# Mode transposes, taps and three context convolutions issued among the field groups

**Trace summary.** How to read it: one execution, slowest core, us unless ns; L and a number is a source line. 1 busy time by engine, 2 the same in 40 slices (tenths; PEclk the granted TensorE clock), 3 DMA queues, 4 the chain that set the end, 5 groups by cost and what they waited for, 6 DMA issues and landing times. The chain is left out here.

```text
span 1267.5 us, 11447 instructions
## 1 busy us (share of the span) xinstructions
PE 753.8 (59%) x4423; PEld 356.2 (28%) x4423; DVE 851.1 (67%) x1090; ACT 597.0 (47%) x530; POOL 45.7 (4%) x37
## 2 busy tenths in 40 slices
PE   6666845053535344464984984344636435789998
PEld 3354334010111111113332333314334332322222
DVE  5675075999999999975556446877576766443323
ACT  3563455799999999961411121222322311213322
POOL 0000000000000000000000001021021200000000
PEclk9877868566778686776896796666767666578779
DMA  7299169200000000002003017373835201000000
GB/s 258 52 340 372 49 226 364 109 1 0 1 0 0 1 0 1 0 2 48 1 0 133 1 50 233 151 232 134 265 132 200 65 0 18 1 0 9 0 9 17
DMA packets 66468, 110.02 MB, mean 87 GB/s; under 512 B 23344, under 2 KB 57904, under 8 KB 60664
## 3 DMA queue, kind: packets, MB, share of 16 engines
q1 hardware_dynamic: 66424, 109.44, 25.7%
HBM read 74.41 MB, written 35.01 MB: 86 GB/s over the span
## 5 line engine op out<-in xcount | busy, mean ns | idle before, releaser
L831 PE MATMUL ps<-big 128*32 128x128 f32 (+11 forms) x1456 | 379.2, 545 | 75.6 <-POOL big L529 57.9
L831 PE MATMUL ps<-big,amp 128*64 128x512 f32 x512 | 144.1, 727 | 206.6 <-DVE big L1533 206.6
L831 PEld LDWEIGHTS ps<-big 128*32 128x32 f32 (+8 forms) x1456 | 143.3, 181 | 299.0 <-issue 242.8
L656 ACT ACTIVATE big<-xq,lnw,prm 128x1024 f32<-128x1024 f32 x128 | 146.7, 1229 | 0.3
L1533 DVE TENSOR_TENSOR big<-big 128x4096 f32<-128x4096 f32 x32 | 140.2, 4419 | 6.4 <-ACT big L656 6.3
L831 PEld LDWEIGHTS ps<-big,amp 128*64 128x64 f32 x512 | 42.9, 169 | 305.2 <-DVE big L1533 193.6
L663 ACT ACTIVATE big<-big,cst 128x8192 f32<-128x8192 f32 x16 | 114.0, 7126 | 16.6 <-DVE big L1523 16.5
L1920 DVE TENSOR_TENSOR big<-big,ps 128x512 f32<-128x512 f32 x64 | 43.8, 688 | 84.7 <-ACT big L804 84.3
L804 ACT ACTIVATE big<-ps,big 128x512 f32<-128x512 f32 x64 | 44.0, 687 | 114.7 <-PE ps L831 114.7
L1520 DVE TENSOR_SCALAR big<-xd,prm 128x1024 int32<-128x1024 f32 x128 | 94.0, 809 | 0.6
L1523 DVE TENSOR_SCALAR big<-big 128x8192 int32<-128x8192 int32 x16 | 70.8, 4427 | 0.6
(11 more groups left out here) (316 smaller groups left out, 987.5 us busy)
## 6 DMA issues: line engine op xcount, KB each, us to landing
mode_tables_t<-big SPq DMA_DIRECT2D x16, 1024.0 KB, 5.3
big<-mode_tables_t SPq DMA_DIRECT2D x4, 4096.0 KB, 13.2
big<-mode_tables SPq DMA_DIRECT2D x4, 4096.0 KB, 12.6
big<-taps SPq DMA_DIRECT2D x4, 4096.0 KB, 26.3
pos<-rates_and_turns SPq DMA_DIRECT2D x16, 512.0 KB, 7.3
big<-rates_and_turns SPq DMA_DIRECT2D x4, 2048.0 KB, 12.5
mode_tables<-xd SPq DMA_DIRECT2D x8, 1024.0 KB, 8.7
mode_tables<-xq SPq DMA_DIRECT2D x8, 1024.0 KB, 14.2
```

The costliest lines, as they stand in the source:

```text
L656: ins = A(eb[p][:, j, sc], xq[:, p, j], ACT.Exp, scale=prm[:, b, st + j, 9 + sc:10 + sc], bias=lsw[:, sc:sc + 1])
L831: return pe.matmul(out, lhsT, rhs, start=start, stop=stop)
```

**Timings so far.**

| | before |
|---|---|
| time of the profiled execution | 1269.3 us |
| its span | 1267.5 us |
| granted TensorE clock, mean | 0.741 of full speed |
| busy: TensorE / VectorE / ScalarE | 753.8 / 851.1 / 597.0 us |
| 72 to 234 us: TensorE / VectorE / ScalarE busy | 92.02 / 89.02 / 80.15 of 162 us |
| 234 to 549 us: TensorE / VectorE / ScalarE busy | 131.74 / 312.26 / 297.75 of 315 us |
| DMA, 72 to 234 us | 72% of 16 engines, 269 GB/s |

**Reference program.**

```python
# field (L0_attn input): B=4 batches, S=P=1024, 4 scales, D=64
amps = emb[byte_sequence]                       # gathered rows
h = gelu(conv1d(onehot, w1, b1, 3)); h = gelu(conv1d(h, w2, b2, 2))
ctx = sigmoid(conv1d(h, w3, b3, 1))[:, 0, :]
amps = amps * ctx[:, :, None]
xd = continuous_positions[:, None, :] - center[..., None]
for s in range(4):
    z = xd / (abs_w * multiscale_widths[s] + 1e-5)[..., None]
    basis_total += exp(-0.5*z*z) * cos(phase + 2*pi*z) * (amp_scale * scale_weights[s]**2)
field = einsum('bsp,bsd->bpd', basis_total, amps)
# then attention, a mixture, four S4 layers and a second mixture; of an S4 layer:
vand = exp(dtA[:, :, None] * arange(L))         # tables over time, used four layers later
K = 2 * real(einsum('hn,hnl->hl', Cd, vand))    # taps
```

**Modification.** In the prelude only tables are made and stored; the phase of the sine part is made by ScalarE, and rates come as one row spread by TensorE instead of by a broadcast DMA. In the field, each stored unit of eight channels is loaded again into one buffer (`vb`), transposed, copied into one buffer (`pb`), stored and turned into taps. Of the two units of a group ScalarE copies the first and VectorE the second. Context convolutions of batches 1 to 3 run in the field; `xd` and `xq` have one buffer instead of two.

```diff
+            for m in range(16):
+                v_store(m)
...
+            def v_load(e):
+                sp.wait_ge(s["v_ps"], e) if e else None
+                load(vb.rearrange("p h n -> p (h n)"), v_dram[e // 8][:, 1024 * (e % 8):1024 * (e % 8) + 1024], s["vb_in"])
+
+            def p_store(e):
+                sp.wait_ge(s["p_out"], e + 1)
+                load(p_dram[e // 8][:, 1024 * (e % 8):1024 * (e % 8) + 1024], pb.rearrange("p h t -> p (h t)"), s["p_stored"])
...
+            for e in range(32):
+                b = (e - 4) // 8 + 1
+                if e % 8 == 4 and b < B:
+                    if b + 1 < B:
+                        load_bytes(b + 1)
+                    context(b)
...
+                if e + 1 < 32:
+                    v_load(e + 1)
+                p_store(e)
+                if e % 2 and e >= 3:
+                    k_store((e - 3) // 2)
...
+            def sine_phase(m):
...
+                A(vci[m % VR][:, :, 1], tch[m % 4], ACT.Identity, scale=tcol, bias=hcol).then_inc(s["aph_ready"], 1)
+
+            def decay(m):
+                act.wait_ge(s["rb_ps"], m + 1)
...
+            def square_of(g):
+                act.wait_ge(s["xd_ready"], g + 1)
+                if g:
+                    act.wait_ge(par["e_done"][(g - 1) % 2], 2 * ((g - 1) // 2 + 1))
+                A(xq, xd, ACT.Square).then_inc(s["xq_ready"], 1)
...
+            def modes_out(e):
...
+                act.wait_ge(s["v_ps"], e + 1)
+                act.wait_ge(s["taps_ps"], e)
+                if e:
+                    act.wait_ge(s["p_stored"], 16 * e)
+                A(pb.rearrange("p h t -> p (h t)"), ps[:, 4:6, :].rearrange("p a b -> p (a b)"), ACT.Copy).then_inc(s["p_out"], 1)
...
             for g in range(FIELD_GROUPS):
-                (gauss if g % 2 == 0 else wave)(g)
-                (wave if g % 2 == 0 else gauss)(g)
+                b = g // 4 + 1
+                square_of(g)
+                if g % 2 == 0:
+                    gauss(g)
+                    modes_out(2 * g - 2)
+                    if g % 4 == 2 and b < B:
+                        second_gelu(b)
+                    wave(g)
+                else:
+                    if g % 4 == 3 and b < B:
+                        context_out(b)
+                    wave(g)
+                    modes_out(2 * g - 2)
+                    if g % 4 == 1 and b < B:
+                        first_gelu(b)
+                    gauss(g)
+                    if g % 4 == 3 and b < B:
+                        context_exp(b)
...
+                modes(2 * g)
+                taps(2 * g - 1)
+                taps(2 * g)
+                modes(2 * g + 1)
...
+            def modes_out(e):
+                v.wait_ge(s["v_ps"], e + 1)
+                v.wait_ge(s["taps_ps"], e)
+                v.wait_ge(s["p_stored"], 16 * e)
+                TC(pb.rearrange("p h t -> p (h t)"), ps[:, 4:6, :].rearrange("p a b -> p (a b)")).then_inc(s["p_out"], 1)
+
             front(0)
             for g in range(1, FIELD_GROUPS):
                 front(g)
+                if g == 1:
+                    weights(0)
+                if g >= 2:
+                    taps_out(g - 2)
+                if g % 4 == 0 and g // 4 + 1 < B:
+                    one_hot(g // 4 + 1)
                 product(g - 1)
+                modes_out(2 * g - 1)
...
+            taps_out(FIELD_GROUPS - 2)
             product(FIELD_GROUPS - 1)
+            modes_out(2 * FIELD_GROUPS - 1)
+            taps_out(FIELD_GROUPS - 1)
```

More of the change, by code:

```diff
@@ L35 @@
 CHUNKS = 4
+VR, EXR = 6, 8
 HCH = D // CHUNKS
@@ L116, in tower_kernel @@
         w2r = cut(o, 640, parts=64); o += 640
[L117 to L122, removed]
+        xp = [cut(o + L * k, L, dt=I32) for k in range(2)]
+        ohp = [cut(o + L * k, L) for k in range(2)]; o += 2 * L
+        el = cut(o, 68); o += 68
         ldt = cut(o, 2); o += 2
         dtc = cut(o, 2); o += 2
[L125 to L135, removed]
         zk = cut(o, P, parts=64); o += P
-        skip = cut(o, NL, 16); o += NL * 16
         assert o <= 32768, o
+        xd = work[:, 0:2048].rearrange("p (j l) -> p j l", j=2)
+        xq = work[:, 2048:4096].rearrange("p (j l) -> p j l", j=2)
+        oh, xb = work[:, 4096:5128], work[:, 4096:5128].bitcast(I32)
+        h2 = oh[0:64, 2:1028]
+        h1 = work[:, 5128:6156]
+        w1t = work[:, 6156:6668].rearrange("p (k o) -> p k o", k=4)
+        w2t = work[:, 6668:6988].rearrange("p (k o) -> p k o", k=5)
+        w3t = work[0:64, 6988:6991]
+        b1c, b2c = work[:, 6992:6993], work[:, 6993:6994]
+        kst = work[:, 8032:9056].rearrange("p (k g t) -> p k g t", k=2, t=P)
+        vb = pos[:, 2, :].rearrange("p (h n) -> p h n", n=P)
+        pb = pos[:, 3, :].rearrange("p (h t) -> p h t", t=P)
         eb = [cut(0, 2, SC, L), cut(8192, 2, SC, L)]
@@ L373, in _ @@
                          row[64 * r:64 * r + 64, 5 + k], s["rates_stored"])
-            load(w3t, a["L0_tok_w3"].rearrange("o c k -> c (o k)"), s["w_in"])
[L375 to L387, removed]
+            load(el[64:128, 0:D], a["L0_tok_emb"], s["x_in"])
+            load(el[64:128, D:68], a["L0_tok_locality_shapes"], s["x_in"])
+            sp.wait_ge(s["rates_stored"], 64)
+            for m in range(2):
+                turn_load(m)
+            for l in range(NL):
+                load(ratr[32 * l:32 * l + 1, :], dram(rate_dram, l * D * N, [[D * N, 1], [1, D * N]]), s["rate_in"])
+            for b in range(B):
+                load(xp[b // 2][64 * (b % 2):64 * (b % 2) + 64], dram(a["x"], b * L, [[0, 64], [1, L]]), s["x_in"])
+            sp.wait_ge(s["mask_ready"], 1)
+            load_bytes(0)
+            for m in range(2, 4):
+                turn_load(m)
+            load(b1c, col(a["L0_tok_b1"], 1), s["w_in"])
+            load(w3t, a["L0_tok_w3"].rearrange("o c k -> c (o k)"), s["w_in"])
+            load(b2c[0:64], col(a["L0_tok_b2"], 1), s["w_in"])
+            load(b2c[64:128], col(a["L0_tok_b2"], 1), s["w_in"])
             load(b3c, dram(a["L0_tok_b3"], 0, [[0, P], [1, 1]]), s["w_in"])
@@ L408, in v_store @@
                 sp.wait_ge(s["v_ready"], m + 1)
[L409 to L414, removed]
+                load(v_dram[i][:, c * HCH * P:(c + 1) * HCH * P], vch[m % VR].rearrange("p h r n -> p (h r n)"),
+                     v_stored[m % VR])
+            for m in range(4, 7):
+                turn_load(m)
+            for m in range(16):
+                v_store(m)
+                if m + 7 < 16:
+                    turn_load(m + 7)
+                if m == 3:
+                    for l in range(NL):
+                        load(k_dram[l][:, 0:P], zk, s["zk_stored"])
+                if m == 9:
+                    context(0)
+                    load_bytes(1)
+                if m == 13:
+                    sp.wait_ge(s["rb_ps"], 16)
+                    positions(0)
+                    positions(1)
+            def v_load(e):
[4 more added lines that the diff above has]
+                load(p_dram[e // 8][:, 1024 * (e % 8):1024 * (e % 8) + 1024], pb.rearrange("p h t -> p (h t)"), s["p_stored"])
             def k_store(m):
@@ L420, in k_store @@
                     load(dram(k_dram, (i * D + HCH * c + q) * 2 * P + P, [[4 * 2 * P, 1], [4 * 2 * P, 4], [1, P]]),
[L421 to L444, removed]
+                         kst[32 * q:32 * q + 1, m % 2], par["k_stored"][m % 2])
+            for c in range(VR):
+                sp.wait_ge(v_stored[c], 16 * len(range(c, 16, VR)))
+            v_load(0)
+            for e in range(32):
[4 more added lines that the diff above has]
+                    context(b)
+                if e % 8 == 0 and 0 < e < 24:
+                    positions(e // 8 + 1)
+                if e + 1 < 32:
[3 more added lines that the diff above has]
+                    k_store((e - 3) // 2)
             k_store(15)
@@ L448, in _ @@
                 sp.wait_ge(par["field_ps"][j], FIELD_GROUPS // 2)
-            for c in range(CHUNKS):
-                sp.wait_ge(p_stored[c], 16 * NL)
-                sp.wait_ge(v_stored[c], 16 * NL)
+            sp.wait_ge(s["p_stored"], 16 * 32)
             for j in range(2):
-                sp.wait_ge(par["k_stored"][j], 64 * 2 * NL)
+                sp.wait_ge(par["k_stored"][j], 64 * 8)
             sp.wait_ge(s["zk_stored"], 16 * NL)
@@ L583, in context_out @@
                 if b >= 2:
[L584 to L592 removed]
+                    act.wait_ge(s["htr_ps"], b - 1)
@@ L630, in _ @@
-            modes_out(15)
+                A(vch[m % VR], vch[m % VR], ACT.Sin, scale=TWO_PI, bias=n3pi).then_inc(s["sin_done"], 1)
+            act.wait_ge(s["const_in"], 48)
+            for m in range(4):
+                if m < 3:
+                    sine_phase(m)
+                decay(m)
+            for m in range(4):
+                sines(m)
+                if m < 3:
+                    sine_phase(m + 3)
+            act.wait_ge(s["row_dve"], 3)
```

(205 more changed lines are left out.)

326 lines of the change are left out of this document (139 added, 187 removed).

**Forecast.** The prediction took VectorE's gapless work to bound the front of the kernel and the field. A prelude gain of 105 us less 41 work, 32 waits and 8 drain left 24 us less: 1246 us, range 1215 to 1278.

**Outcome.** The edit cost 1.4% of the run time.

The changed kernel takes 1284.53 us (median of 20 runs, 1272.71 to 1298.12) against 1267.05 us for the kernel before (20 runs). The ratio is 1.0144, with a 95% interval of 1.0116 to 1.0171: slower by about 17 us, 1.4%, where 1246 us had been forecast.

A forecast was written before the change was run, and what follows sets the result against it.

The forecast's parts named there:

- The bound before the field: Prelude: VectorE's work, 4.3 us a chunk, 68 us in all, about 105 us with the rest, starts the field near 122 us.
- the forecast gain of 105 us: Prelude: the field begins near 122 us instead of at 227.06 us, as only the tables stay there.
- The field's price: Field: added copies, one-hots and weights 41 us, a new wait 32 us, and a drain of some 8 us.
- 41 us of work: Field: taps and PSUM copies in 16 groups cost 33 us; one-hots and weights make it 41 us.
- 32 us of waits: Field, odd groups: VectorE's copy waits for the store behind ScalarE's wave and copy, about 4 us a pair of groups.
- 8 us of drain: End of field: draining the last copies, taps and stores ahead of the attention weights costs some 8 us.
- The strongest way to the other side: Field stalls take pairs from 41.1 to 54 us, 103 us more with drain; prelude gives 90 us: 1283 us; slower 0.19.

**Why the prediction was wrong.**

**The bound before the field.** The prediction said that VectorE's own work ends the new prelude: 16 chunks at 4.3 us and some 37 us of other work, without gaps, so that the field begins near 122 us instead of 227 us and 105 us are gained. This step failed. The work was sized well (99.6 us of VectorE work were measured against about 105 forecast); what was left out is that VectorE stands idle for 76 of the 176 us, where the forecast allowed some 17 at the beginning: its first phases began at 28.64 us, and it then waited 43.8 us for sine phases that ScalarE makes. The field began at 175.96 us, and the gain was 51.1 us instead of 105.

**The main cause of the slower time.** The turned units moved into the field cost it 63.9 us: without them it lasts 343.5 us instead of 407.4. The prelude that they left shortened by only 51.1 us, because its length comes from a chain in program order through ScalarE, TensorE and VectorE and not from the work of one engine. That could be read before the change: VectorE was busy for 125.9 of the old prelude's 227.06 us (55%), no compute engine for more than 63% of it and the DMA engines for 68%. Two links were shown by taking them away. With TensorE's spreading of the rates left out from the third chunk on, the field started 27.3 us earlier. With the coefficient rows moved into a gap of VectorE, at the same work, it started 15.2 us earlier. With both it started 33.2 us earlier and the kernel took 1246.74 us, a ratio of 0.9767 (0.9693 to 0.9840) to the kernel before; that kernel leaves the spreading out, and its time beside the forecast 1246 us is chance. With the rows moved alone, which leaves nothing out, the kernel took 1266.18 us, a ratio of 0.9969 (0.9919 to 1.0019): no difference from the kernel before that is clear of the scatter. So the chain of the prelude decided the sign: by arithmetic, the forecast gain of 105 us against the field's measured 70.9 would have left a kernel some 34 us faster.

**The spreading of rates.** The prediction did not price it. It replaced a broadcast load, and each chunk's exponential then waited for its matmuls: in the first two bursts of four chunks ScalarE's exponentials came 3.41 us apart (62.04, 65.45, 68.86, 72.28 us in the second) where the operation itself takes 1.11 us. TensorE ran the 16 instructions of such a burst without a gap in 14.0 us, so the spacing is TensorE's own time. In the second burst its granted clock was 0.50; at 1.00, in the two chunks that followed, 8 instructions took 3.70 us. In later chunks TensorE also stood for 3.12 and 13.84 us until an exponential had freed one of the two slots in PSUM. From 42.39 us, where the clock records of the trace begin, to the field the granted clock was 0.58 on average, against 0.77 before the change from the same time to its field; what that slower clock is worth of the 27.3 us, no run shows.

**The field's price.** The prediction had 41 us of work, 32 us of waits and 8 us of drain, 81 us. Measured were 36.9 us more VectorE work and 34.0 us more idle time, 70.9 us in all. Ahead of the copies of the second unit VectorE waited 20.2 us and ahead of the taps 20.0 us, 12.4 of these in the drain. The size was near. The mechanism was not as told: it put the wait for the store into odd groups, where ScalarE's copy follows the wave. Three of the four waits for the store stood in even groups, 8.2 of 11.7 us. With ScalarE's copy placed ahead of the wave the field shortened by 4 us only, and the waits grew in even groups, behind ScalarE's exponentials. What paces a pair of groups is, as the timelines read, ScalarE's string of operations, the store and VectorE's copy; this ring is argued from the trace and half borne out by a run: with ScalarE copying both units the field shortened by 18.0 us, and about half of what VectorE was spared came back as waits for taps.

**The strongest way to the other side.** It was said that the prelude might give only 90 us and that field and drain might take 103 us more, for 1283 us. The time was met (1284.5 us), but by luck: the prelude gave far less and the field took less than that, and the two errors cancelled.

**What stays open.** Beyond the two links, the start stood at 142.73 us, 20 us later than forecast; a wait of 15.3 us for bytes ahead of the first one-hot and one of 12.2 us for a convolution stand there in the trace, and no run took them away. Nor did a run give the sine phases back to VectorE, whose idle time in front of the masks (44.2 us) ties it to ScalarE's order.

**What to carry to other kernels.**

When work is moved out of a stage, sum the engines' busy time for what stays only after asking who waits for whom in program order: an engine that is busy for 57% of a stage does not set its length, and one that was busy for 55% of it before the change had not set it then. A block of small operations in one engine's program, here 15.5 us of rows, stops every engine that feeds on what stands behind it; move it into a gap that the trace shows. And when a wait is taken away in every second group of a software pipeline, look whether the other groups grow by as much before counting it.

**What the runs showed of the hardware.**

A float32 matmul that spreads one row (one contraction row, 512 columns) is no cheaper than a full one, and what it costs follows the granted clock. The program's 32 such calls are 64 instructions on TensorE. Its timeline from the second burst on:

```profile
58.23 14.02 PE L866 MATMUL ps<-pos,cst 1*128 1x512 f32 x16
...
78.76 3.70 PE L866 MATMUL ps<-pos,cst 1*128 1x512 f32 x8
...
121.01 12.17 PE L866 MATMUL ps<-pos,cst 1*128 1x512 f32 x16 [3.12 <-ACT big L605]
147.02 7.19 PE L866 MATMUL ps<-pos,cst 1*128 1x512 f32 x8 [13.84 <-ACT big L605]
```

And windows of the changed kernel, the last line of the kernel before (columns as in the first windows; the counts take in neighbours that reach into a window):

```profile
20.60:34.60 14.00, 13.99 (x17) 5.19 (x17) 7.64 (x15) 5.59 (x5) 0.00 (x0) 1.00 0.69 187
58.20:72.20 14.00, 14.00 (x19) 5.17 (x18) 0.00 (x0) 3.34 (x3) 0.00 (x0) 0.50 0.13 54
78.76:82.46 3.70, 3.70 (x10) 1.40 (x8) 3.50 (x10) 3.70 (x3) 0.00 (x0) 1.00 0.55 177
42.39:175.96 133.57, 70.17 (x162) 29.15 (x161) 82.79 (x131) 69.30 (x55) 0.00 (x0) 0.58 0.44 158
42.39:227.06 184.67, 111.99 (x962) 75.69 (x958) 99.36 (x133) 92.85 (x78) 0.00 (x0) 0.77 0.67 245
```

The 1.00 in the first window is no reading: the clock records of this trace begin at 42.39 us, and the view counts time without a record as full. Where there are records, the instructions of the second burst, at 0.50 (1.2 GHz), start 0.85 us apart, and those of the third, at 1.00 (2.4 GHz), 0.43 us. The clock fell to 0.50 at 52.63 us, while TensorE waited for copies of gathered rows; it rose at 76.53 us, after TensorE had run on from 54.65 us; it fell again at 83.35 us, when TensorE had run out of work, and stayed there to 172.10 us, while TensorE worked in bursts with waits of 3 to 15 us between them. In the first burst, without a record, the instructions start 0.85 us apart.

The Trainium skill, in "TensorE: Matmul & The Clock Gate", section "Why this matters for your kernels", says that a single matmul with 32 contraction rows takes as long as one with 128. No run here has 32 rows; with one row the trace agrees. At a clock of 1.00, 128-row instructions of the first convolution start at 44.61, 45.04 and 45.47 us, 0.43 us apart like the one-row ones; at 0.50, two of the next batch start at 170.27 and 171.13 us, 0.85 us apart like the one-row ones. A short contraction saved nothing.

The burst at 121.01 us took 12.17 us for 16 instructions, at 0.50, where the second took 14.02 us. Its two halves read their rate rows from partitions 64 and 96, and in the trace they overlap: starts at 125.44 and 126.29 us belong to the first half, those at 125.99 and 127.01 us to the second.

The unchanged code behind the field took 691.9 to 706.9 us over eight profiles, at granted clocks of 0.73 to 0.75. Differences of whole times below that spread say little on a single run; stage marks on VectorE repeated far better, as the start of the field at 175.96, 176.37, 176.41 and 176.01 us in the four kernels that share the prelude.
